# Second attention: all four probability tiles added on GpSimd, one product with ones per group

### What does this kernel compute?

```python
q = q * cos + rotate_half(q) * sin
k = k * cos + rotate_half(k) * sin
attn = jnp.einsum('bhnd,bhmd->bhnm', q, k) * scale
attn = jax.nn.softmax(attn, axis=-1)
out = jnp.einsum('bhnm,bhmd->bhnd', attn, v)
out = out.transpose(0, 2, 1, 3).reshape(B, N, C) @ Wo
```

### What does the change do?

GpSimd adds the tiles of every group one after the other into `SUMB`: 0 and 1, then 2, then 3, each add in two halves of two heads. The denominators take one product of `SUMB` with ones. The denominators of a sequence's last group move from step 0 to step 1 of the next sequence, what follows from them moves by a step too, and the first output projection unit goes from step 4 to step 6.

```diff
-UNITS = [("V", 2), ("Q", 2), ("K", 2), ("V", 3), ("O", 0), ("Q", 3), ("K", 3), ("O", 1),
+UNITS = [("V", 2), ("Q", 2), ("K", 2), ("V", 3), ("Q", 3), ("K", 3), ("O", 0), ("O", 1),
          ("O", 2), ("Q", 4), ("K", 4), ("O", 3), ("Q", 5), ("K", 5), ("V", 4), ("V", 5)]
...
-        if c == 0 or (t == 1 and g > 0):
+        if t == 1:
             order.append(("D", g - 1))
...
-                def sum_01(g, half):
+                def sum_probs(g, t, half):
                     heads = slice(2 * half, 2 * half + 2)
-                    if half == 0:
+                    if t == 1 and half == 0:
                         since(pool, c_sum, KC * n + g)
-                    pool.wait_ge(c_exp, 2 * STEPS * n + 2 * (TT * g + 1) + half + 1)
-                    pool.tensor_tensor(SUMB[:, heads], PT[:, 0, heads], PT[:, 1, heads], ALU.add).then_inc(c_s01, 1)
-
-                def sum_23(g):
-
-                    for half in range(2):
-                        heads = slice(2 * half, 2 * half + 2)
-                        pool.wait_ge(c_exp, 2 * STEPS * n + 2 * (TT * g + 3) + half + 1)
-                        pool.wait_ge(c_pv, STEPS * n + TT * g + 3)
-                        pool.tensor_tensor(PT[:, 2, heads], PT[:, 2, heads], PT[:, 3, heads], ALU.add).then_inc(c_s23, 1)
+                    pool.wait_ge(c_exp, 2 * STEPS * n + 2 * (TT * g + t) + half + 1)
+                    if t > 1:
+                        pool.wait_ge(c_s01, 6 * (KC * n + g) + 2 * (t - 2) + half + 1)
+                    pool.tensor_tensor(SUMB[:, heads], PT[:, 0, heads] if t == 1 else SUMB[:, heads], PT[:, t, heads], ALU.add).then_inc(c_s01, 1)
...
                     if t == 0 and g > 0:
-                        sum_23(g - 1)
+                        sum_probs(g - 1, 3, 0)
+                        sum_probs(g - 1, 3, 1)
...
                     if t in (2, 3):
-                        sum_01(g, t - 2)
+                        sum_probs(g, t - 1, 0)
+                        sum_probs(g, t - 1, 1)
...
+                sum_probs(KC - 1, 3, 0)
+                sum_probs(KC - 1, 3, 1)
...
-                    if c == 3 and not first:
-                        normalise(n - 1, 3)
                     if c == 4:
                         ln_norm(seq(*nxt))
+                        if not first:
+                            normalise(n - 1, 3)
...
-                    if c == 1 and not first:
+                    if c == 2 and not first:
                         invert(n - 1, 3)
-                    if c == 3 and not first:
+                    if c == 4 and not first:
                         low(n - 1, 3)
...
-                        if t < 2:
-                            since(act, c_s01, 2 * turn)
-                        elif t == 2:
-                            since(act, c_sum, turn)
-                        elif g > 0:
-                            act.wait_ge(c_s23, 2 * (KC - 1) * n + 2 * g)
-                        else:
-                            since(act, c_sum, turn)
+                        since(act, c_s01, 6 * (turn - 1) + 2 * max(t, 1))
...
                     if t == 2 and g > 0:
                         evacuate_sums(n, g - 1, 2 * ring_pair(("D", g - 1)))
+                    elif t == 2 and not first:
+                        evacuate_sums(n - 1, KC - 1, 2 * ring_pair(("D", -1)))
...
                 def denominators(n, g, bank):
-                    pe.wait_ge(c_s01, 2 * (KC * n + g) + 2)
-                    parts = [SUMB, PT[:, 2]]
-                    if g < KC - 1:
-                        pe.wait_ge(c_s23, 2 * (KC - 1) * n + 2 * g + 2)
-                    else:
-                        parts.append(PT[:, 3])
-                    for i, part in enumerate(parts):
-                        for h in range(HG):
-                            mm = pe.matmul(PS[HD * h:HD * h + HD, bank, :], ONES[:], part[:, h], start=i == 0, stop=i == len(parts) - 1)
+                    pe.wait_ge(c_s01, 6 * (KC * n + g) + 6)
+                    for h in range(HG):
+                        mm = pe.matmul(PS[HD * h:HD * h + HD, bank, :], ONES[:], SUMB[:, h], start=True, stop=True)
                     mm.then_inc(c_sum, 1)
...
                         attend(n - 1, STEPS - 1)
-                        denominators(n - 1, KC - 1, pair_free(("D", -1)))
                     if t == 1 and g > 0:
                         denominators(n, g - 1, pair_free(("D", g - 1)))
+                    elif t == 1 and not first:
+                        denominators(n - 1, KC - 1, pair_free(("D", -1)))
```

More of the change, by code:

```diff
@@ L255, in build @@
         c_s, c_max, c_mm, c_mt, c_mr = sem("c_scores"), sem("c_max"), sem("c_minus_max"), sem("c_minus_max_T"), sem("c_minus_max_rows")
-        c_st, c_exp, c_s01, c_s23 = sem("c_scores_T"), sem("c_exp"), sem("c_probs_summed_01"), sem("c_probs_summed_23")
+        c_st, c_exp, c_s01 = sem("c_scores_T"), sem("c_exp"), sem("c_probs_summed")
         c_pv, c_oev, c_sum, c_sev = sem("c_attn"), sem("c_attn_evacuated"), sem("c_denominators"), sem("c_denominators_evacuated")
@@ L1067, in c_body @@
                             evacuate_o(n - 1, KC - 1)
-                            evacuate_sums(n - 1, KC - 1, 2 * ring_pair(("D", -1)))
                         else:
@@ L1084, in c_body @@
                         split_x(*nxt, (phase, n), range(2 * (c - 6), 2 * (c - 5)))
-                    if c in (0, 3) and not first:
-                        normalised_hi(n - 1, 2 + (c == 3))
+                    if c in (0, 4) and not first:
+                        normalised_hi(n - 1, 2 + (c == 4))
                     if c in (12, 13):
```

### Where does the old version spend its time?

The page is one execution under the profiler, slowest core; times in us unless marked ns, Lnnn a source line. Parts: engine busy times, 40 slices in busy tenths (PEclk is TensorE's granted clock), DMA queues, the critical chain, the costliest instruction groups (busy, mean ns, idle before and its releaser), DMA issues.

```text
span 2999.3 us, 39206 instructions
## 1 busy us (share of the span) xinstructions
PE 2884.8 (96%) x14845; PEld 2035.8 (68%) x14845; DVE 1239.0 (41%) x1910; ACT 950.9 (32%) x1415; POOL 685.7 (23%) x441
## 2 busy tenths in 40 slices
PE   7999999999999999989999999999989999999998
PEld 5888887788888888744444444444437888888887
DVE  5444544532222222455665556556554322122121
ACT  1232232233323333224333333343342222222221
POOL 0010000011101111044555445454450000000000
PEclk9999999999999999999999999999999999999999
DMA  5312113411001111110011010110114110111100
GB/s 201 134 46 91 45 45 118 141 53 46 14 32 45 45 45 56 46 46 26 9 57 39 25 53 11 53 57 7 57 44 141 67 46 0 45 45 45 45 32 15
DMA packets 107148, 162.73 MB, mean 54 GB/s; under 512 B 17488, under 2 KB 34104, under 8 KB 107080
## 3 DMA queue, kind: packets, MB, share of 16 engines
q1 hardware_dynamic: 107080, 161.80, 15.9%
HBM read 127.62 MB, written 33.88 MB: 54 GB/s over the span
## 4 chain that ended last, share of the span: by engine, by line
PE 88%; DVE 4%; issue 2%; ACT 2%; DMA 1%; POOL 1%; SPq 1%; DVEq 0%; ACTq 0%; POOLq 0%
PE psum L1104 25%; PE psum L1106 23%; PE psum L1105 23%; PE psum L1374 4%; PE psum L1363 4%; PE psum L1391 4%; PE psum L1404 2%; PE psum L1156 2%; PE psum L1377 1%; DVE row_max_heads L816 1%; DVE pe_operands L760 1%; PE psum L1128 1%; ACT work L939 1%; DVE pe_operands L660 1%; POOL work L490 1%
## 5 line engine op out<-in xcount | busy, mean ns | idle before, releaser
L1104 PE MATMUL psum<-pe_operands 128*128 128x512 f32 x3200 | 1289.7, 403 | 31.3 <-DVE pe_operands L760 11.7
L1106 PE MATMUL psum<-pe_operands 128*128 128x512 f32 x3200 | 1253.2, 392 | 0.0
L1105 PE MATMUL psum<-pe_operands 128*128 128x512 f32 x3200 | 1252.5, 391 | 0.0
L1104 PEld LDWEIGHTS psum<-pe_operands 128*128 128x128 f32 x3200 | 603.2, 188 | 327.8 <-issue 152.7
L1106 PEld LDWEIGHTS psum<-pe_operands 128*128 128x128 f32 x3200 | 603.5, 189 | 129.9
L1105 PEld LDWEIGHTS psum<-pe_operands 128*128 128x128 f32 x3200 | 604.3, 189 | 114.8
L760 DVE TENSOR_TENSOR pe_operands<-work,pe_operands 128x512 fp32r<-128x512 f32 x256 | 187.6, 733 | 1014.2 <-ACT pe_operands L997 1014.2
L816 DVE TENSOR_REDUCE row_max_heads<-psum 128x2 f32<-128x1024 f32 x256 | 301.4, 1219 | 241.9 <-PE psum L1363 240.9
L1056 ACT ACTIVATE probabilities_T<-psum 128x1024 f32<-128x1024 f32 x256 | 248.3, 1023 | 462.4 <-PE psum L1377 462.4
L490 POOL TENSOR_TENSOR work<-work 128x512 f32<-128x512 f32 x128 | 174.4, 1380 | 735.5 <-DVE work L787 403.5
L994 ACT ACTIVATE work<-psum 128x512 f32<-128x512 f32 x128 | 76.6, 598 | 471.8 <-PE psum L1106 471.8
(11 more groups left out here) (98 smaller groups left out, 1751.2 us busy)
## 6 DMA issues: line engine op xcount, KB each, us to landing
work<-in_x SPq DMA_DIRECT2D x16, 1024.0 KB, 6.3
work<-x_after_a SPq DMA_DIRECT2D x16, 1024.0 KB, 6.7
weight_stage<-in_W SPq DMA_DIRECT2D x64, 256.0 KB, 3.0
work<-x_after_b SPq DMA_DIRECT2D x16, 1024.0 KB, 5.5
work<-x_after_c SPq DMA_DIRECT2D x16, 1024.0 KB, 5.6
conditioning_weights<-in_Wc SPq DMA_DIRECT2D x6, 2048.0 KB, 12.1
work<-gates SPq DMA_DIRECT2D x32, 256.0 KB, 6.2
x_after_a<-work SPq DMA_DIRECT2D x8, 1024.0 KB, 4.3
```

What stands on the lines that cost most here:

```text
L1104: pe.matmul(out, xh, wh, start=start, stop=False)
L1105: pe.matmul(out, xh, wl, start=False, stop=False)
L1106: return pe.matmul(out, xl, wh, start=False, stop=stop)
```

### How long did it take before?

| | |
|---|---|
| time, median of 3 runs | 3004.01 us (3002.39 to 3007.69) |
| profiled execution, its own time | 3001.12 us |
| its span | 2999.3 us |
| TensorE busy (matmul) | 2884.8 us, 96% |
| VectorE busy | 1239.0 us, 41% |
| ScalarE busy | 950.9 us, 32% |
| GpSimd busy | 685.7 us, 23% |
| mean granted TensorE clock | 0.993 |

### What happened to the run time?

New time over old: 0.9986, so close to no change.

| | before | after |
|---|---|---|
| time, median | 3003.91 us (20 runs) | 3000.16 us (2996.44 to 3006.62, 20 runs) |
| ratio to before, 95% interval | | 0.9986 [0.998, 0.9993] |
| profiled execution, span | 2999.3 us | 2995.4 us |
| TensorE busy | 2884.8 us | 2855.5 us |
| GpSimd busy | 685.7 us | 871.2 us |

The kernel became faster by some 4 us, not by 28. TensorE lost 29 us of busy time, so the products are gone, but the span fell by 3.9 us only: nearly all of the saving (25 us) stands as idle time of TensorE. The clock is not where it went: its median is 0.990 both over the 20 runs after and over the seven runs of the kernel before that were made beside the experiments.

What follows compares the result with a forecast made beforehand. TensorE was taken to bound the second attention. From 3004 us, 34 for removed products came off, 5 for the late end and 1 for returning waits were added: 2976 us, between 2964 and 2990; faster 0.91.

Steps and rivals of the forecast that it cites:

- That TensorE sets the pace, and that work taken out of its stream shortens the kernel: Second attention: TensorE, busy 852.67 of 895 us, sets the pace; work removed from its stream should shorten the kernel.
- That 40 products at 0.86 us of stream are 34 us: Second attention: 40 products with ones, eight overlapping matmuls each, go; at 0.86 us apiece the kernel gains 34 us.
- That GpSimd gets 190 us more and its sums arrive in time, except at the end: Second attention: 80 more half adds of 2.37 us, latency hidden between sequences; last product some 4 to 5 us later.
- That work put on GpSimd does not lengthen the kernel so long as its results come in time: Second attention: GpSimd, busy 448.59 of 895 us, can take more work without lengthening the kernel if results are timely.
- waits of TensorE for VectorE's row maxima and for freed banks return 1 us in the sum: TensorE's waits for VectorE: a few microseconds were said to return; the sum carries them as +1 us.
- The new order was given no price: The sum has terms for removed products, the late end and returning waits, none for the reordering of steps.
- The way to the other side that was named, rotary adds queued on GpSimd so that scores come late: Rotary adds behind two half adds; 32 groups' scores 1.3 us later, 42 us, about 3018 us; slower given 0.04.

### Why was the prediction wrong?

The prediction was 2976 us, and the kernel took 3000.16. Step by step:

**That TensorE sets the pace, and that work taken out of its stream shortens the kernel: held where nothing else came in between.** TensorE lost 29 us of busy time, and the steps of a sequence in which it waits for nothing new became shorter by what was taken out.

**That 40 products at 0.86 us of stream are 34 us: held as a price of the stream.** Steps 9 and 13 of a sequence, which lost one product each, became 1.25 and 0.86 us shorter (0.3 of the 1.25 was a short wait of TensorE); step 0, which lost its three-part product, 2.60 us, and step 1, which got one of a single part, 0.83 us longer.

**That GpSimd gets 190 us more and its sums arrive in time, except at the end: held.** Its busy time rose by 185.5 us. TensorE waited for GpSimd's sums once, 5.9 us at the last product, where the prediction had put 4 to 5 us of delay (its own times, 2259.9 in place of 2254.4 us, give 5.5).

**That work put on GpSimd does not lengthen the kernel so long as its results come in time, and that waits of TensorE for VectorE's row maxima and for freed banks return 1 us in the sum: this is the step that failed.** GpSimd was taken as a free engine because it was busy for half of the time. But while one of its adds of two SBUF tiles runs (2.37 us each), some of VectorE's operations stand still: those that combine two SBUF tiles, and those that scale an SBUF tile (the statistics of the rows, which read one SBUF tile, do not: 684 ns, and 683 with 64 more adds). Four normalisations of the next sequence's rows in step 4 went from 1.90 to 4.94 us, an add of 128 x 4 elements in step 2 from 0.54 to 2.02. VectorE's reads of PSUM bank 7, into which TensorE's projection units go, come behind them in its order, and TensorE's waits for the rotation's reads, of which there were none worth a row before, came to 26.6 us. That is the main cause of the outcome. With the adds of tiles 2 and 3 cut to four columns, and all else as in the change, the kernel took 2957.78 us: these adds cost 42 us, more than the 34 us that the products were worth. With 64 needless adds put into the kernel before, it took 3028.3 us in place of 3004.3. Between the two profiled executions, of the change and of the change with the cut adds, the span differs by 36.2 us (2995.4 and 2959.2) and TensorE's idle time by 31.6: its waits for bank 7 fell by some 26 us (26.6 and 5.7 to 6.1), and the wait of 5.9 us at the last product went. TensorE's busy time is 4.6 us lower with the same products, which stays unexplained. The 6 us between 36 and 42 lie within the noise; the intervals of the two ratios leave about 7 us either way.

**The new order was given no price: missed too, to the other side.** With the order alone, old adds and old products, the kernel took 2992.9 us, 11 us less than before. Step 4 became 1.6 us shorter, as its row maxima no longer queue behind a subtraction that itself stands still beside GpSimd's adds (1.79 us). That the kernel became faster at all, as forecast, was luck: it is owed to this order, and against it the new summing lost 7 us. Added up, -11 for the order, -34 for the products and +42 for the adds give about -3, against -4 measured. Only the first of the three is measured by itself: the 34 us are the prediction's estimate, and the run with the cut adds has fewer full adds than the kernel before (64 against 112), so the 42 us hold a part that the old adds had cost too.

**The way to the other side that was named, rotary adds queued on GpSimd so that scores come late, did not occur.** No wait of TensorE for a rotary add has a row, and the waits at the start of the scores without a named releaser are 15.6 us, 15.5 before. The danger was not that GpSimd would be late, but that it would hold up VectorE.

The Trainium skill, page "SBUF — State Buffer", section "Who interferes with whom", says that VectorE and GpSimd share one pair of SBUF ports as an exclusive lock, held for a whole instruction; that on VectorE a two-input operation with both inputs in SBUF, or a `tensor_scalar` in a two-port mode, contends with it; and that `tensor_reduce` does not. The traces agree with the first two: normalisations cut to 8 columns, a `tensor_scalar`, took up to 2.43 us beside adds of 2.37 us, and the 128 x 4 add, with two SBUF inputs, took 2.02; whether the normalisations ran in a two-port mode no row shows. The row maxima are a `tensor_reduce` and took 1.22 us with 64 more adds and without, but they read PSUM, so no run here shows it for a `tensor_reduce` of an SBUF tile. Read as a rule of this kernel ahead of the prediction, it would have asked which VectorE operations lie within the 190 us of new adds, and what waits behind them. The kernel before shows the price too: its sign change of the row maxima, 16 columns, took 0.18 us at the shortest and up to 2.05 us beside an add.

### What carries over to other kernels?

Before work is moved to GpSimd, look in the trace for VectorE operations that already take longer beside a GpSimd operation than alone, list those of their kind that will fall into the new stretch (here, with two SBUF tiles as inputs, or scaling one), and price each at the rest of the GpSimd operation on top of its own length; what counts is what stands behind them in VectorE's order, here the reads that free TensorE's bank. A change that carries its own reordering should be priced in two parts: here the order alone won 11 us and the new summing within it lost 7.

### What did the runs show of the hardware that was not expected?

An operation on VectorE with next to no work is not cheap beside GpSimd: 8 columns took up to 2.43 us, where the same operation on 512 columns has a median of 0.54. Work from PSUM on VectorE is untouched: the row maxima took 1219 ns before, 1216 with 64 more adds. So are the statistics of the rows, which read one SBUF tile of 512 columns: 684 ns before, 683 with 64 more adds, also where they begin while an add runs.
